# A graph network's middle section in batches of four chunks, and a flux product that reads PSUM

## The diff under test

In the flux pass the product of the normed MLP output and the difference of the rows is taken from PSUM in eight pieces (one SCALAR_TENSOR_TENSOR each, the reciprocal deviation as its scalar) and no longer from the copy in SBUF in one operation. ScalarE writes one of the two scaled flux parts to PSUM and the other to SBUF; VectorE adds them in place in PSUM, and adds the product to that. To free a PSUM bank the two hidden layers share one. The weights of the combination are made at the start of the flux pass, and the flux parts of the nodes are loaded there into hid and agg.

Between the passes one block replaces the sequence of blocks: seven batches of up to four chunks run through TensorE, VectorE, ScalarE and the stores with semaphores. k, v and q come out of one matmul of 192 columns per chunk, squares are taken by ScalarE, and the gathers wait for the stores of k and v, the loads of the attention pass for those of q.

```diff
                     def flux_sum(g):
                         v.wait_ge(f1, done(g))
-                        prior(v, v_ready, g, 2)
-                        v.tensor_tensor(fl[g.slot(2)], ft[:, :, 0, :], ft[:, :, 1, :], ALU.add).then_inc(f_ready, 1)
+                        v.tensor_tensor(fl, ft1[g.slot(2)], fl, ALU.add).then_inc(f_ready, 1)
...
-                        v.wait_ge(t_ready, done(g))
                         prior(v, v_ready, g, 1)
-                        v.tensor_tensor(ub, out[:, :, D:2 * D], s.rows[g.slot(s.slots)][:, :, CM:CM + D], ALU.mult
-                                        ).then_inc(u_ready, 1)
+                        for j in range(G):
+                            c = (j % UT) * P + (j // UT) * D
+                            ins = v.scalar_tensor_tensor(out=ub[:, j, :], in0=bank[ybank[g.slot(2)]][:, c:c + D],
+                                                         scalar=rstd[:, j:j + 1], in1=s.rows[g.slot(s.slots)][:, j, CM:CM + D],
+                                                         op0=ALU.mult, op1=ALU.mult)
+                        ins.then_inc(u_ready, 1)
                         v.wait_ge(u_ready, done(g))
                         v.wait_ge(f_ready, done(g))
-                        v.tensor_tensor(out[:, :, 0:D], ub, fl[g.slot(2)], ALU.add).then_inc(v_ready, 1)
+                        v.tensor_tensor(out[:, :, 0:D], ub, fl, ALU.add).then_inc(v_ready, 1)
...
-                        pe.matmul(bank[1 + i][:, :], abd[i][:, :], (h1b, h2b)[i], start=True, stop=True).then_inc(out, 1)
+                        pe.matmul(hbank, abd[i][:, :], (h1b, h2b)[i], start=True, stop=True).then_inc(out, 1)
...
-                    def flux_scaled(g, a, b):
+                    def flux_scaled(g):
                         r = s.rows[g.slot(s.slots)]
                         act.wait_ge(nv_ready, done(g))
-                        prior(act, f_ready, g, 1)
-                        for j in range(a, b):
-                            for k in range(2):
-                                ins = act.activation(ft[:, j, k, :], r[:, j, CF + k * D:CF + (k + 1) * D], ACT.Copy,
-                                                     scale=r[:, j, WR + k:WR + k + 1])
-                        if b == G:
-                            ins.then_inc(f1, 1)
+                        prior(act, f_ready, g, 2)
+                        for j in range(G):
+                            act.activation(ft1[g.slot(2)][:, j, :], r[:, j, CF + D:CF + 2 * D], ACT.Copy, scale=r[:, j, WR + 1:WR + 2])
+                        prior(act, v_ready, g, 1)
+                        for j in range(G):
+                            ins = act.activation(fl[:, j, :], r[:, j, CF:CF + D], ACT.Copy, scale=r[:, j, WR:WR + 1])
+                        ins.then_inc(f1, 1)
...
+                back(Batch(0))
+                for i in range(NBT + 1):
+                    if i >= 1:
+                        turn(Batch(i - 1))
+                    if i + 1 < NBT:
+                        back(Batch(i + 1))
+                    if i >= 1:
+                        project_kvq(Batch(i - 1))
+
+            @block.vector
+            def _(v):
+                def combine(g):
+                    v.wait_ge(backed, g.i + 1)
+                    p, z, nv = back_of(g), g.xs(), nv_m[:, 0:g.m, :]
+                    v.tensor_copy(nv, p[:, :, 2 * D:2 * D + 2])
+                    dve(v, v.scalar_tensor_tensor(out=z, in0=p[:, :, D:2 * D], scalar=2.0, in1=z, op0=ALU.add, op1=ALU.mult))
+                    dve(v, v.tensor_tensor(z, z, p[:, :, 0:D], ALU.add))
+                    for k, f in enumerate((hid, agg)):
+                        for j in range(g.m):
+                            ins = v.scalar_tensor_tensor(out=z[:, j, :], in0=f[:, g.b + j, :], scalar=nv[:, j, k:k + 1],
+                                                         in1=z[:, j, :], op0=ALU.mult, op1=ALU.add)
+                        dve(v, ins)
...
+                sp_io.all(v)
+                for i in range(NBT + 2):
+                    if i < NBT:
+                        combine(Batch(i))
+                        center_x(Batch(i))
+                    if i >= 2:
+                        rest_q(Batch(i - 2))
+                    if i < NBT:
+                        variance_x(Batch(i))
+                    if i >= 2:
+                        low_q(Batch(i - 2))
+                    if i < NBT:
+                        scale_x(Batch(i))
...
+                for i in range(NBT + 2):
+                    if 1 <= i <= NBT:
+                        keep_xt(Batch(i - 1))
+                    if i < NBT:
+                        square_x(Batch(i))
+                    if i >= 2:
+                        mid_q(Batch(i - 2))
+                    if i < NBT:
+                        root_x(Batch(i))
+                    if 1 <= i <= NBT:
+                        keep_kv(Batch(i - 1))
...
-        with nc.Block() as block:
-            @block.tensor
-            def _(pe):
-                for b in range(NB):
-                    to = bank[b // 4][0:NP, (b % 4) * P:(b % 4 + 1) * P]
-                    pe.matmul(to, of_nodes(0, P, b), w_u, start=(b % 4 == 0), stop=False, skip_group_check=True)
-                    pe.matmul(to, of_nodes(1, D + 1, b), w_x[0:D + 1, :], start=False, stop=True, skip_group_check=True)
...
-        residual(agg[:, :, :])
-
-        turn_nodes(xs, featT)
-        qs = hid[:, :, :]
-        for n, to in (("k", kv[:, :, 0:D]), ("v", kv[:, :, D:2 * D]), ("q", qs)):
-            project(featT, D + 1, wts[n][:, :], D)
...
+                for i in range(NBT + 1):
+                    if i < NBT:
+                        g = Batch(i)
+                        sp.wait_ge(kv_kept, i + 1)
+                        sp.dma_start(in_kv[:, g.b:g.b + g.m, :], kv[:, g.b:g.b + g.m, :]).then_inc(kv_out, 16)
+                    if i >= 1:
+                        g = Batch(i - 1)
+                        sp.wait_ge(low_kept, i)
+                        sp.dma_start(in_split[:, g.b:g.b + g.m, :], parts_flat[:, g.b:g.b + g.m, :]).then_inc(split_out, 16)
...
                 @block.gpsimd
                 def _(pool):
+                    pool.wait_ge(kv_out, 16 * NBT)
                     s.gather(pool, s.summed)
```

More of the change, by code:

```diff
@@ L1783, in general_path @@
     def general_path():
-        spent.extend(front_sems + prep_sems)
         with nc.Block() as block:
@@ L2433, in window_path @@
     def window_path():
-        front_o = 2 * NB * NP
+        front_o = 14 * 1024
         kv = mem[0:NP, front_o:front_o + NB * 2 * D].rearrange("p (b w) -> p b w", b=NB)
@@ L2564, in by_tile, with of_nodes, middle_weights @@
             return a.rearrange("p (j q d) -> p j q d", j=UT, q=2)
+        w_u, w_x, w_kvq = (mem[:, AT_ACC - 1000 + o:AT_ACC - 1000 + o + n] for o, n in ((0, 2 * D), (130, 2 * D + 2), (260, 3 * D)))
+        w_kvq = w_kvq[0:D + 1, :]
+        def of_nodes(k, n, b):
+            return acc[0:n, k, b * NP:(b + 1) * NP]
+        def middle_weights(v):
+            v.memset(w_u, 0.0)
+            dve(v, v.memset(w_x, 0.0))
+            v.tensor_copy(w_u[0:D, 0:D], ident[0:D, 0:D])
+            v.scalar_tensor_tensor(out=w_u[D:P, D:P], in0=ident[D:P, D:P], scalar=-1.0, in1=alwb[D:P, :],
+                                   op0=ALU.mult, op1=ALU.mult)
+            v.tensor_tensor(w_x[0:D, 0:D], ident[0:D, 0:D], albb[0:D, :], ALU.mult)
+            v.tensor_scalar(w_x[D:D + 1, D:P], albb[D:D + 1, :], -1.0, None, ALU.mult)
+            v.tensor_copy(w_x[D:D + 3, P:P + 2], ident[D:D + 3, D + 1:D + 3])
+            for k, n in enumerate("kvq"):
+                v.tensor_copy(w_kvq[:, k * D:(k + 1) * D], wts[n][:, :])
+            for a in xt:
+                v.memset(a[D:D + 1, :], 1.0)
+        xt = [mem[0:D + 1, AT_ACC - 2000 + u * 500:AT_ACC - 1500 + u * 500] for u in range(2)]
         def flux_windows():
@@ L2577, in flux_windows @@
              f_ready, nv_ready, half) = (s.sem(n) for n in names.split())
-            ft = s.take([2 * 512]).rearrange("p (g k d) -> p g k d", k=2, d=D)
-            fl = [s.take([512]).rearrange("p (g d) -> p g d", d=D) for u in range(2)]
+            ft1 = [s.take([512]).rearrange("p (g d) -> p g d", d=D) for u in range(2)]
             ub = s.take([512]).rearrange("p (g d) -> p g d", d=D)
@@ L2582, in flux_windows @@
             zbank, ybank, sbank = (0, 7), (3, 4), (5, 6)
+            hbank, fl = bank[1], bank[2].rearrange("p (g d) -> p g d", d=D)
             wd = [P, G, D]
@@ L2589, in _ @@
                     s.gather(pool, s.summed)
+                    for c in front_sems + prep_sems:
+                        pool.sem_clear(c)
                 @block.sync
@@ L2593, in _ @@
                     rows_there(sp)
+                    for k, f in enumerate((hid, agg)):
+                        sp_io.by(sp.dma_start(f[:, :, :], chunks_of(rows_d)[:, :, CF + k * D:CF + (k + 1) * D]), 16)
                     def step(at):
@@ L2665, in step @@
                             keep(g)
```

(138 more changed lines are left out.)

2 lines of the change are left out of this document (removed).

## The computation

```python
def _L2_gnn_ref(x, e, nvec, edge_index, ...):
    x_send = x[src]
    x_recv = x[dst]
    fs = _mlp(x_send, flux_Wh, flux_bh, flux_Wo, flux_bo, flux_ln_w, flux_ln_b)
    fr = _mlp(x_recv, flux_Wh, flux_bh, flux_Wo, flux_bo, flux_ln_w, flux_ln_b)
    flux_send = jnp.einsum('ecd,ed->ec', fs.reshape(n_e, c, SPACEDIM), nvec)
    flux_recv = jnp.einsum('ecd,ed->ec', fr.reshape(n_e, c, SPACEDIM), nvec)
    a_ws = _mlp((x_send + x_recv) * 0.5, a_Wh, a_bh, a_Wo, a_bo, a_ln_w, a_ln_b)
    flux = 0.5 * (flux_send + flux_recv) - 0.5 * a_ws * (x_send - x_recv)
    agg = jax.ops.segment_sum(flux, dst, num_segments=x.shape[0])
    return x + agg
...
def _L3_gnn_ref(x, edge_index, edge_type, num_nodes, ...):
    Q = (x @ Wq.T + bq).reshape(-1, NUM_HEADS, HEAD_DIM)
    K = (x @ Wk.T + bk).reshape(-1, NUM_HEADS, HEAD_DIM)
    V = (x @ Wv.T + bv).reshape(-1, NUM_HEADS, HEAD_DIM)
    ...
...
x = _layernorm(x + _L0_gnn_ref(...), axis=-1)
x = _layernorm(x + _L1_gnn_ref(x, edge_index), axis=-1)
x = _layernorm(x + _L2_gnn_ref(...), axis=-1)
x = _layernorm(x + _L3_gnn_ref(...), axis=-1)
```

## The kernel as it stood

| | us |
|---|---|
| median of three runs (2932.39 to 2936.35) | 2932.83 |
| profiled execution, its own time | 2934.47 |
| profiled execution, its span | 2931.5 |
| PE busy | 1908.2 (65%) |
| VectorE (DVE) busy | 1649.7 (56%) |
| GpSimd (POOL) busy | 1555.6 (53%) |
| ScalarE (ACT) busy | 1466.1 (50%) |

### Profiler output for the unedited kernel

How to read it: one execution, slowest core, us unless ns; L and a number is a source line. 1 busy time by engine, 2 the same in 40 slices (tenths; PEclk the granted TensorE clock), 3 DMA queues, 4 the chain that set the end, 5 groups by cost and what they waited for, 6 DMA issues and landing times. The chain is left out here.

```text
span 2931.5 us, 50336 instructions
## 1 busy us (share of the span) xinstructions
PE 1908.2 (65%) x13146; PEld 1537.4 (52%) x13242; DVE 1649.7 (56%) x3945; ACT 1466.1 (50%) x5977; POOL 1555.6 (53%) x1612
## 2 busy tenths in 40 slices
PE   4666689984888887777878755255555555555552
PEld 2222269973666666666656654244444444444442
DVE  8999966683444544445444443355555555555534
ACT  2333310023656665666666520366666666666660
POOL 3000000015777777777777700577777777777740
PEclk9999999995878989989898875555555555555555
DMA  2000000014555555555555510222222222222210
GB/s 50 1 0 0 0 9 1 2 50 124 141 140 143 141 143 142 144 143 144 142 143 144 138 34 20 76 71 69 68 71 68 68 70 68 69 70 68 68 39 12
DMA packets 157107, 226.54 MB, mean 77 GB/s; under 512 B 79654, under 2 KB 118597, under 8 KB 157013
## 3 DMA queue, kind: packets, MB, share of 16 engines
q0 software_dynamic: 62720, 180.33, 22.3%
q1 hardware_dynamic: 92525, 44.28, 5.5%
q10 hardware_dynamic: 1768, 0.81, 0.1%
HBM read 215.83 MB, written 9.43 MB: 77 GB/s over the span
## 5 line engine op out<-in xcount | busy, mean ns | idle before, releaser
L2520 POOL DMA_INDIRECT mem<-rows_d,src_i x784 | 768.2, 980 | 255.6 <-issue 237.9
L2520 POOL DMA_INDIRECT mem<-kv_d,src_i x784 | 741.2, 945 | 297.6 <-issue 238.7
L3023 ACT ACTIVATE mem<-mem 128x16 f32<-128x16 f32 x3136 | 632.7, 293 | 3.2
L2742 ACT ACTIVATE mem<-psum,ab 128x512 f32<-128x512 f32 x294 | 201.6, 686 | 400.2 <-PE psum L2689 248.6
L2760 ACT ACTIVATE mem<-mem 128x64 f32<-128x64 f32 x1568 | 383.7, 336 | 0.0
L3004 PE MATMUL psum<-ident,mem 8*128 8x8 f32 x784 | 183.4, 359 | 271.8 <-DVE mem L2941 271.8
L3004 PEld LDWEIGHTS psum<-ident,mem 8*128 8x128 f32 x784 | 174.0, 323 | 298.2 <-DVE mem L2941 298.2
L2714 PEld LDWEIGHTS psum<-mem 128*128 128x128 f32 x1568 | 276.5, 209 | 94.4 <-issue 87.3
L2607 DVE TENSOR_REDUCE mem<-mem 128x8 f32<-128x512 f32 x98 | 67.4, 688 | 420.4 <-ACT mem L2747 420.4
L1142 PE MATMUL psum<-mem 128*125 128x500 bf16 x784 | 209.2, 390 | 144.7 <-DVE mem L1129 121.8
L2689 PE MATMUL psum<-mem,abd 128*128 128x512 f32 x392 | 241.9, 702 | 85.0 <-ACT mem L2742 85.0
(11 more groups left out here) (333 smaller groups left out, 3101.5 us busy)
## 6 DMA issues: line engine op xcount, KB each, us to landing
mem<-rel_d SPq DMA_DIRECT2D x392, 64.0 KB
mem<-rows_d,src_i POOLq DMA_INDIRECT x784
mem<-kv_d,src_i POOLq DMA_INDIRECT x784
win<-split_d SPq DMA_DIRECT2D x392, 7.5 KB
mem<-flag_d SPq DMA_DIRECT2D x196, 8.0 KB
rows_d<-agg SPq DMA_DIRECT2D x3, 627.0 KB
rows_d<-hid SPq DMA_DIRECT2D x3, 627.0 KB
mem<-rows_d SPq DMA_DIRECT2D x1, 1562.5 KB
```

The source lines that it names most:

```text
L2520: pool.indirect_dma_start(self.rows[u][:, j, 0:self.width], None, self.tab, bass.IndirectOffsetOnAxis(ap=src_i[:, c:c + 1], axis=0)).then_ ...
L2742: act.activation(to, bank[src_bank][:, :], ACT.Relu, bias=ab[:, i:i + 1]).then_inc(out, 1)
L3023: ins = act.activation(out[:, j, c], r[:, j, D + h * HD:D + (h + 1) * HD], ACT.Copy, scale=out[:, j, D + h:D + h + 1])
```

## Expected

GpSimd's gathers were taken to bound the flux pass and VectorE's chain the batches between passes: 2932.8 - 27 - 77 = 2829, with some TensorE clock risk 2832 us, 8 times in 10 between 2817 and 2850.

## On the chip

Faster: a run takes 3.5% less time than it did.

The changed kernel takes 2834.84 us (median of four runs, 2830.16 to 2838.10) against 2934.57 us for the kernel before in the same comparison: ratio 0.965, 95% interval 0.9634 to 0.9666. The forecast was 2832 us, in a range of 2817 to 2850.

What follows compares the result with a forecast made beforehand.

Steps and rivals of the forecast that it cites:

- GpSimd sets the pace of the flux pass: Flux pass: GpSimd issues 784 gathers of 980 ns, 0.30 us between them, while VectorE idles 420.4 us in all.
- wide VectorE operations with both inputs in SBUF lengthen gathers: Flux pass: long gathers lie where VectorE runs a 128x512 TENSOR_TENSOR all in SBUF; one took 1.34 us.
- the attention pass's 945 ns: Flux pass: with a PSUM operand in all three wide operations, gathers drop to this length; 784 x 0.035 = 27 us saved.
- The product in eight pieces costs less than 1 us a group: Flux pass: splitting the product costs VectorE under 1 us a group, inside its idle time.
- The way to a slower kernel: Flux pass: split product and PSUM reuse stretch the chain past the gathers by 1 us a group, giving 2954 us; slower 0.025.
- A gap of 58 us: Between the passes: 42 us of batches, 7 before, 5 behind and 4 for the last store; 77 us saved from 135.
- VectorE's chain decides: Between the passes: VectorE sets the pace of seven batches, an estimated 6 to 6.5 us each, 42 us in all.
- a row of seven: Between the passes: a 256-column VectorE operation costs 0.32 us (2.21 / 7); nine of these in a batch.
- a risk of up to 10 us: Between the passes: TensorE at its lower clock could stretch a batch to 8 us, costing 10 us more.
- where 7 had been allowed: Between the passes: 7 us before the first batch, a term of the 58 us gap.
- where 5 and 4 had been: Between the passes: 5 us behind the last batch and 4 us for the last store, terms of the 58 us gap.
- The attention pass moved as a whole: Attention pass: it moves as a whole, with no saving counted for it in the sum.

## Looking back

### Why the prediction was right

**The main cause.** The kernel went from 2934.6 to 2834.8 us for two separate reasons. The gap between the last flux sum and the first gather of the attention pass shrank from 135.2 to 59.4 us, since TensorE, VectorE, ScalarE and the stores work on different batches at once. With the same batches run one after the other the gap was 110.1 us, and with the stores held until the end it was 82.0 us: overlap of the engines is worth 50.7 us and overlap of the stores 22.6 us of the 75.8 us, as far as effects of single undoings may be set side by side. And the mean of the 784 gathers of the flux pass went from 980 to 948 ns, 24.0 us from first to last, because none of them is held up any more by a wide VectorE operation with both inputs in SBUF. With the flux pass alone put back the mean was 981 ns and the kernel took 2856.6 us.

**GpSimd sets the pace of the flux pass, and wide VectorE operations with both inputs in SBUF lengthen gathers: right.** The forecast took the attention pass's 945 ns for the new length, 27 us saved; measured 948 ns, 24.0 us. Before, the 133 gathers that began inside such an operation took 1146 ns in the mean and the other 651 took 946 ns: 133 times 0.2 us covers the whole difference. The cause was tested: with nothing changed but the place of the flux part's tile, SBUF and not PSUM, while the product stayed in its eight pieces, the mean went to 977 ns and the pass took 24.4 us longer. With the product alone read from SBUF in one operation it took 7.3 us longer; the 57 gathers that began inside that operation took 1121 ns, and the 92 that began inside the two wide sums with an input in PSUM took 946 ns. So it is the inputs' place, not the cutting of the product. The Trainium skill says this ("SBUF — State Buffer", section "Who interferes with whom"): a VectorE instruction with two SBUF inputs contends with a GpSimd instruction that reads SBUF, and the one that issues later blocks until the other ends. The traces agree for gathers that come later: with the tile in SBUF a gather that began 0.04 us after the start of such an operation took 1.46 us against 0.95. They don't show the reverse: wide operations that began while a gather ran took 0.68 to 0.72 us, their usual length. The same section infers that a `tensor_tensor` doesn't stall the generation of DMA descriptors; these gathers, which GpSimd issues, were lengthened by it, and the measurement decides.

**The product in eight pieces costs less than 1 us a group, in VectorE's idle time: right.** 1.62 against 0.69 us, and VectorE still waits 3.4 us a group for ScalarE. The way to a slower kernel, a flux chain stretched past the gathers, needed 1 us a group beyond this slack; the gathers waited 1.8 us in all for buffers. That margin is not wide: in the three other kernels with the same flux pass they waited 0.6 to 9.5 us.

**A gap of 58 us: the size was right, 59.4 us, but not every step behind it.** The forecast said that VectorE's chain decides, 6 to 6.5 us a batch, and put 42 us into the sum, the lower end of that. For the first four batches VectorE's chain did decide: they begin 5.8 us apart. Within it there were eight 256-column operations and not nine, and each took 0.34 to 0.56 us from its start to that of the next operation, where 0.32 had been read off a row of seven in the kernel before. From the turn of the first batch on TensorE was granted 0.5 of full speed, which is its 1.2 GHz level, and its share of a batch then took 6.8 us, all of it busy. It fell behind batch by batch, and VectorE waited for it ahead of the fifth and the sixth batch, 0.8 and 0.9 us. In the run with the flux pass put back TensorE's mean clock in the gap was 0.71, six batches began 5.8 us apart throughout, and the gap was 56.6 us. The six began within 29.1 us there and within 31.0 us in the kernel after, so the lower clock, named as a risk of up to 10 us, cost 1.9 us.

**A held-up operation was not in the sum.** VectorE's TENSOR_SCALAR on 125x4 took 4.82 us instead of 0.17, beginning inside GpSimd's 5.34 us memset and ending with it. With the memset moved behind the last normed batch it took 0.17 us and the gap was 55.3 us: 4.2 us less. With the 1.9 us of TensorE's clock it makes up the 44.9 us of the batches (six at 5.8 us, 3.5 us for the last, which has one chunk, 1.9 and 4.65), where 42 had been forecast. The rest of the sum made up for it: 4.2 us before the first batch where 7 had been allowed, and 10.3 us from the last normed batch to the gather where 5 and 4 had been. So the total came out closer than its terms, and that is luck.

**The end of the flux pass was taken as unchanged and grew by 3.1 us.** From the last gather to the end of the last sum it took 25.6 us before and 28.7 after. The flux pass from its first gather to its last sum thus saved 20.9 us and not 27. The longer product can explain 0.9 us of the growth, in the last group, but in the run with the product still in eight pieces and the flux part's tile in SBUF this stretch took 26.0 us. It took 25.1 to 26.0 us in all kernels in which wide operations lengthen gathers and 28.6 to 30.8 in the others, so it goes with the gathers' length; why is open.

**The attention pass moved as a whole: right**, 1081.4 and 1081.1 us.

### What to carry to other kernels

When GpSimd's gathers pace a loop, look at their single lengths in the timeline, not only at their count: where some take 1.3 us and others 0.95, look for the VectorE operation that spans their start, and give it an input in PSUM, even if that makes VectorE's own work longer but still within its idle time. A chain of blocks over all data, each on one engine, is worth cutting into batches even when no work goes away; count the slowest engine per batch at both of TensorE's clock levels, for here the same matmuls ran mostly at the lower one in one kernel and for a good part of the time at the higher one in another. Put a large GpSimd memset where VectorE has nothing on the chain.

### What the runs showed of the hardware

- Two inputs in SBUF matter at the start of a gather, and the delay follows what is left of the operation. In the four kernels that have such 128x512 operations, 358 flux gathers began at least 0.035 us into one with 0.15 us or more of it left: each took 0.945 us plus what was left less 0.11 to 0.13 us. The 27 that began within 0.035 us of the operation's start took 0.94 to 0.95 us, as if undisturbed.
- In the attention pass a TENSOR_TENSOR of 0.68 us on 8 partitions with both inputs in SBUF runs in every group, and the mean gather there stays at 944 to 949 ns in all runs. That is its place: in six of the eight kernels no gather began inside it. The only one of all that began with more than 0.1 us of it left, 0.20 us, took 1.02 us. That is one gather, but it says that eight partitions are enough.
- The blocking goes the other way too: a memset of 5.34 us on GpSimd held a VectorE TENSOR_SCALAR of four elements a partition for 4.65 us, and the operation queued behind it, while a TENSOR_REDUCE that ran inside the same memset took its usual 0.42 us. The Trainium skill has both halves in the section named above: whoever issues first keeps the shared pair for the whole instruction, `tensor_scalar` can take a mode that needs it and `tensor_reduce` never does; the trace agrees.
- The granted clock in the gap differed between kernels that run the same instructions there, 0.53 and 0.71, and the matmuls took 43.0 and 33.6 us. The lower one came with the changed flux pass, in its two variants as well (0.53), the higher one with that of before; what in TensorE's work ahead of the gap makes the difference wasn't separated.
